# Slot attention with transposed slot scores, a VectorE scan for the sums and another order of the unit

## The diff under test

The slot scores are computed transposed: slots of head 0 on PSUM partitions 0 to 63, of head 1 on 64 to 127, tokens in the free dimension. The sums of es are a scan over tokens on VectorE, in the same layout. The scaled scores are turned on TensorE, the maximum comes negated from PSUM, and ScalarE makes the exp with it as bias, head by head, and their sums. The turned probabilities are multiplied by the reciprocal sums on VectorE. The sine product of q and the low part of the k weights go from VectorE to GpSimd. The projections of q, k and v with gate are issued in pieces between the steps of the unit, and the order of the steps changes on every engine. In the diff, wiring of the preamble and of the last unit is left out.

```diff
                 def slot_scores(u, b):
-                    after(pe, ac_qet, u)
+                    after(pe, ve_qet, u)
+                    pe.wait_ge(ac_es, u + 1)
                     pe.wait_ge(ve_at, 2 * u + 2)
-                    for h in range(2):
-                        m = slice(h * M, (h + 1) * M)
-                        pe.matmul(ps_p[:, h * M:(h + 1) * M], at[:, h, 0:P], es[:, b % 2, m], start=True, stop=True)
-                        pe.matmul(ps_p[:, (2 + h) * M:(3 + h) * M], at[:, h, P:T], es[:, b % 2, m], start=True, stop=False)
-                        mm = pe.matmul(ps_p[:, (2 + h) * M:(3 + h) * M], at[:, h, T:T + P], es[:, b % 2, P + h * M:P + (h + 1) * M], start=False, stop=True)
+                    heads = [slice(h * M, (h + 1) * M) for h in range(2)]
+                    for h, m in enumerate(heads):
+                        pe.matmul(ps_p[m, 0:T], es[:, b % 2, m], at[:, h, 0:T], start=True, stop=False)
+                    for h, m in enumerate(heads):
+                        mm = pe.matmul(ps_p[m, P:T], es[:, b % 2, P + h * M:P + (h + 1) * M], at[:, h, T:T + P], start=False, stop=True)
                     mm.then_inc(pe_p, 1)
 
+                def turn_scores(u):
+                    pe.wait_ge(ve_ok, u + 1)
+                    for tt in range(TT):
+                        mm = pe.transpose(ps_ok[:, tt * P:(tt + 1) * P], okT[:, tt * P:(tt + 1) * P], ident)
+                    mm.then_inc(pe_okt, 1)
...
# TensorE, step(u, p, b)
-                        project_qk(u + 1, np_, nb)
+                        project_q(u + 1, np_, nb)
                     if is_first(u):
                         pe.wait_ge(s1_full, 2)
                     slot_scores(u, b)
-                    if not is_first(u):
+                    if is_last(u):
                         turn_outputs(u - 1)
+                    else:
+                        project_k(u + 1, np_, nb)
+                    turn_scores(u)
...
                         slots(u + 1, np_, nb)
-                        project_vg(u + 1, np_, nb)
...
+                        project_vg(u + 1, np_, nb, 0)
+                        if not is_first(u):
+                            turn_outputs(u - 1)
+                        project_vg(u + 1, np_, nb, 1, range(0, 1))
                         turn_probs(u)
...
+                        project_vg(u + 1, np_, nb, 1, range(1, KT))
                         token_weights(u, b)
...
                         if not is_first(u):
-                            project_out(u - 1, p - 1 if b == 0 else p, (b - 1) % B, [0])
-                        slot_sums_high(u + 1)
-                        token_weights(u, b)
-                        slot_sums_low(u + 1)
-                        if not is_first(u):
-                            project_out(u - 1, p - 1 if b == 0 else p, (b - 1) % B, [1])
+                            project_out(u - 1, p - 1 if b == 0 else p, (b - 1) % B)
...
# ScalarE
                     act.activation(es[:, b % 2, :], sc[:, :], ACT.Exp).then_inc(ac_es, 1)
-                    after(act, pe_c, n)
-                    act.wait_ge(ac_es, n + 1)
-                    copy(esh[:, :], es[:, b % 2, 0:T]).then_inc(ac_esh, 1)
+
+                def exp_scores(u):
+                    act.wait_ge(ve_mx, u + 1)
+                    after(act, pe_qet, u)
+                    after(act, ve_zs, u)
+                    for g in range(4):
+                        m = slice(g % 2 * M, (g % 2 + 1) * M)
+                        ins = act.activation(ee[:, g // 2, m], ps_ok[:, g * M:(g + 1) * M], ACT.Exp, bias=nmx[:, g:g + 1],
+                                             accum_out=sume[:, g:g + 1])
+                    ins.then_inc(ac_exp, 1)
...
# ScalarE, step(u, p, b)
-                        swap(u + 1, ps_q, swq, ac_swq, pe_q, ve_qsin)
+                        swap_q(u + 1)
                         if b == 2 and has_next_pair(p):
                             split_q(p + 1)
-                            split_k(p + 1)
-                        swap(u + 1, ps_k, swk, ac_swk, ve_kcos, po_ksin)
-                    if not is_first(u):
+                    exp_scores(u)
+                    if is_last(u):
                         outputs_turned(u - 1)
...
                     else:
+                        swap_k(u + 1)
+                        exp_slots(u + 1, nb)
+                        if not is_first(u):
+                            outputs_turned(u - 1)
+                        values(u + 1, nb, 0)
                         gate_tanh(u + 1, 0)
                         values(u + 1, nb, 1)
                         gate_tanh(u + 1, 1)
+                    if b == 2 and has_next_pair(p):
+                        split_k(p + 1)
...
# VectorE
+                def cumulate(n, b):
+                    ve.wait_ge(ac_es, n + 1)
+                    after(ve, ve_enz, n)
+                    e = es[:, b % 2, T:2 * T]
+                    ve.tensor_tensor_scan(cum[:, :], e, e, 0.0, ALU.add, ALU.bypass).then_inc(ve_cum, 1)
...
+                    ve.reciprocal(enzT[:, :], cum[:, :]).then_inc(ve_enz, 1)
+
+                def scaled_scores(u):
+                    ve.wait_ge(pe_p, u + 1)
+                    ve.wait_ge(ve_enz, u + 1)
+                    after(ve, pe_okt, u)
+                    ve.scalar_tensor_tensor(out=okT[:, :], in0=ps_p, scalar=float(DK) ** -0.5, in1=enzT[:, :],
+                                            op0=ALU.mult, op1=ALU.mult).then_inc(ve_ok, 1)
...
+                    ve.tensor_reduce(nmx[:, :], groups(ps_ok), AX, ALU.max, negate=True).then_inc(ve_mx, 1)
...
+                    ve.tensor_tensor(qeT[:, :], ps_qet, enzT[:, :], ALU.mult).then_inc(ve_qet, 1)
...
# VectorE, step(u, p, b)
+                        root_argument(u - 1)
+                    if not is_last(u):
+                        times_cos(u + 1, ps_q, qcos, pe_q, po_qr, ve_qcos)
+                    scaled_scores(u)
+                    if not is_first(u):
                         gated(u - 1, (b - 1) % B)
+                    max_scores(u)
                     if not is_last(u):
...
                         times_cos(u + 1, ps_k, kcos, pe_k, po_kr, ve_kcos)
...
                         clip(u + 1)
...
+                        slot_weights(u)
+                        if not is_first(u):
+                            low_outputs(u - 1)
+                        cumulate(u + 1, nb)
+                        gates(u + 1, nb, 0)
+                        gates(u + 1, nb, 1)
                     causal_weights(u)
...
# GpSimd, step(u, p, b)
                         inverse_root(u - 1)
+                    if not is_last(u):
+                        rotate_q(u + 1)
+                        rotate_k(u + 1)
                     if b == 1:
                         low_wo(p)
                     if b == 2 and has_next_pair(p):
                         low_q(p + 1)
...
+                        low_k(p + 1)
+                        low_vg(p + 1)
```

More of the change, by code:

```diff
@@ L108, in decoder_layer @@
         es = sb("es", [P, 2, 2 * T])
[L109 to L112, removed]
+        cum = sb("cum", [P, T])
+        enzT = sb("enzT", [P, T])
         at = sb("at", [P, 2, 384])
         wt = sb("wt", [P, 2, 384])
[L115 to L118, removed]
+        okT = sb("okT", [P, T])
+        ee = sb("ee", [P, TT, P])
         qeT = sb("qeT", [P, T])
-        mx = sb("mx", [P, 4])
+        nmx = sb("nmx", [P, 4])
         sume = sb("sume", [P, 4])
@@ L183, in decoder_layer @@
         s1_cp, s1_last = sem("s1_cp"), sem("s1_last")
[L184 to L193, removed]
+        pe_q, pe_k, pe_s, pe_vg, pe_a, pe_p, pe_okt, pe_qet, pe_w2, pe_o, pe_ogt, pe_wo = (
+            sem("pe_" + n) for n in ("q", "k", "s", "vg", "a", "p", "okt", "qet", "w2", "o", "ogt", "wo"))
+        ac_swq, ac_swk, ac_at, ac_ogh, ac_es, ac_exp, ac_val, ac_th, ac_sq = (
+            sem("ac_" + n) for n in ("swq", "swk", "at", "ogh", "es", "exp", "val", "th", "sq"))
+        ve_ss, ve_zs, ve_ze, ve_at, ve_og, ve_qcos, ve_kcos, ve_ok, ve_mx, ve_qet, ve_ogl, ve_cum, ve_sc = (
+            sem("ve_" + n) for n in ("ss", "zs", "ze", "at", "og", "qcos", "kcos", "ok", "mx", "qet", "ogl", "cum", "sc"))
+        ve_gate, ve_enz, ve_wt, ve_acc = (sem("ve_" + n) for n in ("gate", "enz", "wt", "acc"))
+        po_rstd, po_qsin, po_ksin, po_qr, po_kr = (
+            sem("po_" + n) for n in ("rstd", "qsin", "ksin", "qr", "kr"))
         ld_tail, ld_w2 = sem("ld_tail"), sem("ld_w2")
@@ L309, in passes, with project, project_q @@
                     return mm
-                def project_qk(n, p, b):
-                    after(pe, ve_qcos, n)
-                    after(pe, ac_swq, n)
+                def project(o, n, b, m):
+                    cols, f = slice(b * T, (b + 1) * T), slice(m * P, (m + 1) * P)
+                    return passes(o[:, (m % 2) * T:(m % 2 + 1) * T], [(wh[:, k, f], wl[:, k, f], xh[:, k, cols], xl[:, k, cols]) for k in range(KT)])
+                def project_q(n, p, b):
```

(200 more changed lines are left out.)

53 lines of the change are left out of this document (7 added, 46 removed).

## The program it belongs to

```python
q, k = rope(hs @ Wq.T), rope(hs @ Wk.T);  v, g = hs @ Wv.T, hs @ Wg.T     # 256 tokens x 128
s = clip(hs @ Ws1.T @ Ws2.T + bs2, -32, 32)                               # 256 tokens x 64 slots
z = cumlogsumexp(s, axis=tokens);  es = exp(s);  enz = exp(-z)
A = tril(q @ k.T * DK ** -0.5)
ok = enz * (A @ es)
qv = softmax(ok, axis=slots)
W2 = tril((qv * enz) @ es.T)
o = W2 @ v
out += (rms_norm(o) * g_norm * silu(g)) @ Wo.T
```

## The kernel as it stood

| what | value |
| --- | --- |
| median of 3 runs | 571.07 us (567.96 to 572.9) |
| span of the profiled execution | 566.2 us |
| TensorE busy | 531.8 us (94%) |
| VectorE busy | 497.9 us (88%) |
| ScalarE busy | 298.2 us (53%) |
| GpSimd busy | 281.3 us (50%) |

### Its profile

How to read it: one execution, slowest core, us unless ns; L and a number is a source line. 1 busy time by engine, 2 the same in 40 slices (tenths; PEclk the granted TensorE clock), 3 DMA queues, 4 the chain that set the end, 5 groups by cost and what they waited for, 6 DMA issues and landing times. The chain is left out here.

```text
span 566.2 us, 11567 instructions
## 1 busy us (share of the span) xinstructions
PE 531.8 (94%) x3804; PEld 483.4 (85%) x3804; DVE 497.9 (88%) x1024; ACT 298.2 (53%) x653; POOL 281.3 (50%) x241
## 2 busy tenths in 40 slices
PE   5889899989998999899989998999899979999995
PEld 4779799989998999899989998999899967779795
DVE  4889999999999999999999999999999998868675
ACT  5556545655664566456645664566456534445542
POOL 1465645564556455646565566456646555212011
PEclk9999999999999999999999999999999989999998
DMA  8091200020002000200020002000000010000001
GB/s 289 31 396 66 79 3 8 10 79 0 13 6 79 0 19 0 79 0 19 0 79 0 19 0 79 0 19 0 0 0 2 1 43 33 1 1 20 20 1 38
DMA packets 5559, 21.63 MB, mean 38 GB/s; under 512 B 546, under 2 KB 1826, under 8 KB 4003
## 3 DMA queue, kind: packets, MB, share of 16 engines
q1 hardware_dynamic: 5538, 21.38, 10.4%
HBM read 20.33 MB, written 1.05 MB: 38 GB/s over the span
## 5 line engine op out<-in xcount | busy, mean ns | idle before, releaser
L643 ACT ACTIVATE rot<-ps 64x512 f32<-64x512 f32 x128 | 75.9, 593 | 78.3 <-PE ps L308 42.2
L308 PE MATMUL ps<-xh,wh 128*128 128x256 f32 x256 | 76.0, 297 | 10.0 <-DVE wl L956 6.8
L1254 POOL TENSOR_TENSOR rstd<-ze,con 128x4 f32<-128x4 f32 x32 | 32.6, 1019 | 83.8 <-DVE ze L931 83.8
L308 PE MATMUL ps<-xl,wh 128*128 128x256 f32 x256 | 73.4, 287 | 0.0
L308 PE MATMUL ps<-xh,wl 128*128 128x256 f32 x256 | 73.3, 286 | 0.0
L1290 POOL TENSOR_TENSOR okm<-ok,mx 128x256 f32<-128x256 f32 x32 | 19.7, 616 | 80.4 <-DVE mx L1144 80.4
L308 PEld LDWEIGHTS ps<-xh,wh 128*128 128x128 f32 x256 | 49.8, 195 | 11.3 <-issue 11.2
L681 ACT ACTIVATE sq<-ps 128x512 f32<-128x512 f32 x32 | 19.0, 595 | 74.3 <-PE ps L418 74.3
L1242 POOL TENSOR_TENSOR rot<-rot,con 128x512 f32<-128x512 f32 x32 | 54.9, 1715 | 3.6 <-ACT rot L643 3.6
L918 DVE RECIPROCAL enz<-ps 128x256 f32<-128x256 f32 x32 | 55.7, 1741 | 0.0
L308 PE MATMUL ps<-wh,xl 128*128 128x512 f32 x128 | 50.5, 395 | 0.0
(11 more groups left out here) (163 smaller groups left out, 1683.0 us busy)
## 6 DMA issues: line engine op xcount, KB each, us to landing
wraw<-w_pairs SPq DMA_DIRECT2D x7, 1088.0 KB, 4.9
woraw<-wo_pairs SPq DMA_DIRECT2D x8, 256.0 KB, 2.6
ctxf<-ctx_feat SPq DMA_DIRECT2D x1, 2048.0 KB, 7.8
ctxt<-ctx_tok SPq DMA_DIRECT2D x1, 2048.0 KB, 12.3
acc<-x_tok SPq DMA_DIRECT2D x1, 1024.0 KB, 9.0
w1raw<-w SPq DMA_DIRECT2D x1, 1024.0 KB, 13.3
rot<-w SPq DMA_DIRECT2D x1, 1024.0 KB, 4.7
ctxf<-x_feat SPq DMA_DIRECT2D x1, 768.0 KB, 7.3
```

The lines of the kernel that those rows point to most:

```text
L308: mm = pe.matmul(o, a, b, start=first and n == 0, stop=last and n == len(ops) - 1)
L643: return act.activation(o, i, ACT.Copy)
L1254: po.tensor_tensor(rstd[:, :], ze[:, :], con[:, C_HALF:C_HALF + 4], ALU.pow).then_inc(po_rstd, 1)
```

## A guess before measuring

The prediction took a loop of waits through the engines, longer than either TensorE's or VectorE's work, as the bound. From 571 us, plus 16 for ordinary units, less 5 for switches of pairs, it forecast 582 us, between 556 and 600.

## On the chip

New time over old: 1.0824, so slower.

The changed kernel took 615.82 us (median of 4 runs, 613.73 to 620.87) against 569.52 us before, measured beside it: a ratio of 1.0824, 95% interval 1.0763 to 1.0885. It is slower by 46.3 us. The profiled execution, 619.1 us long, was the slowest of the four, so its sums are a little larger than the medians' difference.

What follows compares the result with a forecast made beforehand.

Steps and rivals of the forecast that it cites:

- TensorE gets lighter, to a floor of about 12.9 us: Attention loop: four triangular matmuls leave, two transposes come, slot scores may halve; TensorE's unit falls from 13.48 to about 12.9 us.
- The order of the waits makes a loop of 14.0 us: Attention loop: waits through ScalarE, VectorE and output matmuls take about 14.0 us a unit, with a scan of 0.7 us.
- the scan's wait for GpSimd makes it 14.7 us: VectorE's scan waits for the end of GpSimd's addition of k, some 0.7 us more, giving 14.7 us a unit.
- 24 ordinary units at mostly +0.7 us: Units of the attention loop without a switch of pairs: +1.0 us or less each, mostly +0.7, adding 16 us.
- The switch of pairs gives back 0.7 us seven times: Units where weights switch, one in four: the k part leaves VectorE, giving back 0.7 us seven times, 5 us off.
- The other side, 550 us: Strongest opposite case: scan misses GpSimd, units near 13.1 us, switch's 1.9 us goes, 550 us; faster by over 1%: 0.30.

## Review

### Why the prediction was right in direction and wrong in size

**The main cause.** The kernel got 46.3 us slower, mainly because the new order put GpSimd's work in the way at three places (the scan behind GpSimd's addition of k in every unit, the low part of Wo once in a pair, the low part of the slot weights behind GpSimd's other low parts at a switch of pairs), and TensorE idled there and then ran part of the time at half clock. With the scan reading one operand from PSUM, so that it no longer waited for GpSimd's addition of k, the low part of Wo made ahead of the rotation, and the low part of the slot weights moved to the next unit, the kernel took 563.46 us, 0.9911 of the kernel before, all else in the change left as it was. In that order of cure: Wo 615.82 to 600.5 us, the scan 600.5 to 585.66 us, the slot weights 585.66 to 563.46 us. The shares depend on the order, since the waits cover one another: the scan alone gave 10.2 us. The last share is more than the change had added there: the kernel before paid 1.9 us at each switch too (15.40 against 13.51 us).

**Where the sum fell short.** The forecast added 11 us (24 ordinary units +16, the switches -5); the two profiled executions lie 52.9 us apart. The largest part was put at nothing: the eight units with the low part of Wo got 25.5 us longer, 17 us more than an ordinary unit's 1.04 us each, through the wait and the half clock behind it. The units with a switch gave +7.8 us where -5 was forecast. The ordinary loop's 1.04 us, where 0.7 was taken, makes 8 us. The stretch ahead of the first inverse root got 3.6 us longer, put at nothing too; none of the cures changed that (4.0 us with all three), and its cause was not tested.

**TensorE gets lighter, to a floor of about 12.9 us.** Nearly right. The slot scores on column halves take 0.80 us (279.34 to 280.14) instead of 1.28 us, so the halves do overlap. TensorE's busy time in a unit was 13.26 us, 0.4 us above the floor. The forecast's own terms give a lower one, 13.48 - 0.40 + 0.25 - 0.65 = 12.68 us; no row shows what makes up the difference.

**The order of the waits makes a loop of 14.0 us, and the scan's wait for GpSimd makes it 14.7 us.** Right, with the loop 0.3 us shorter than forecast. Ordinary units took 14.55 and 14.67 us. With its second operand in PSUM the scan took 0.68 us (forecast 0.7) beside GpSimd's addition and the unit 13.71 us; with one exp in place of ScalarE's four, and the scan as it was, the unit took 13.85 us. Both lie on the loop. The Trainium skill, "SBUF — State Buffer", section "SBUF: two separate sides", says that VectorE with two SBUF inputs and GpSimd hold their shared port pair one at a time, for a whole instruction; the traces agree, with 1.53 us for the scan with two SBUF operands and 0.68 us with one, beside the same GpSimd addition. With two SBUF operands and no GpSimd work beside it, moved behind the causal weights, the scan took 0.68 us as well.

**24 ordinary units at mostly +0.7 us.** This step failed in size. The forecast's own loop of 14.7 us gave +1.1 to +1.2 us for every unit, and the sum took less of it without a reason in the rows. 32 units at the measured +1.04 us are 33 us, which alone would have put the forecast near 600 us.

**The switch of pairs gives back 0.7 us seven times.** Wrong in sign. A unit with a switch took 16.37 us against 15.40; beyond an ordinary unit the switch still cost 1.8 us, as before (1.9 us). The k part, 1.44 us, did leave VectorE, but GpSimd now makes the low parts of q, k, v and gate in one row, and the 64 x 128 operation on VectorE (the low part of the slot weights) waits for them: 1.50 us at a switch (0.30 us before), and the accumulation and the next q projection wait behind it. The operation in the timelines, first before, then after the change:

```profile
234.56 0.30 DVE L965 TENSOR_TENSOR ws<-wraw,ws 64x128 fp32r<-64x128 f32 x1
```

```profile
260.71 1.50 DVE L969 TENSOR_TENSOR ws<-wraw,ws 64x128 fp32r<-64x128 f32 x1
```

With this operation moved to the next unit, on top of the other two cures, a switch cost 0.45 us beyond an ordinary unit (14.15 against 13.70 us).

**Not in the prediction: the low part of Wo.** This is the largest step that failed: the sum had no term for it. On GpSimd it now stands behind the rotation, where it ends after TensorE needs it. TensorE waited up to 2.8 us for it in each of eight units. Making it before the rotation, alone, brought 15.3 us.

**Not in the prediction: the clock.** Each of those long waits can be followed by half clock: one unit with the low part of Wo took 18.58 us, where such units without the fall took 15.70 us. The Trainium skill, "TensorE: Matmul & The Clock Gate", section "HAM oscillation — how this bites in real kernels", tells of a kernel in which a wait ahead of every tile lowers the clock each time; the trace agrees in part, with a granted clock of 0.50 behind four of the eight waits for the low part of Wo in the profiled execution, each up to 2.8 us long.

**The other side, 550 us,** was to come if the scan missed GpSimd, units ran near 13.1 us and the switch's 1.9 us went. In the kernel with all three cures the scan no longer waited (0.68 us) and the switch's cost fell to 0.45 us, but ordinary units took 13.70 us, not 13.1. It took 563.46 us.

### What to carry to other kernels

When work moves from a full engine to one with room, look at what then waits for its new place: a helper engine that is half idle can still end last in every unit. A short VectorE operation with two SBUF operands should not be issued while GpSimd runs a long row; one operand from PSUM, or another moment, frees it. Take out every long wait of TensorE together: while one is left, the lower clock behind it can take back what the other cures gave.

### What the runs showed of the hardware

- A scan over 128 x 256 float32 on VectorE took 0.68 us, and 1.53 us beside a GpSimd addition when both its operands lay in SBUF. The second operand counts although the operation ignores it.
- A VectorE operation on 64 x 128 took 0.29 us alone and 1.99 us beside GpSimd's row of low parts.
- After two waits of TensorE, of 2.07 us and 2.8 us, the granted clock fell to 0.50, half, for at least 2 us and over 5 us; not after every such wait: it fell behind four of eight waits for the low part of Wo.
- Four exps of 64 columns with a sum each took 1.3 us on ScalarE (282.55 to 283.84); each is followed by a read of its sum of 0.2 us that overlaps the next.
